# Index, weight, attribute and edge-term transfers of three and of two chunks joined into one each, in a five-stage graph network kernel

## The edit

The five slots become two parts, slots 0 to 2 and slots 3 and 4. One transfer of each kind loads a whole part once the last of its slots is free, and one transfer stores a part's edge terms. In the steady loop the loads are issued in steps 0 and 2 only, and after `spread_rows`, ahead of the store of that step. In the first turn of a pass both parts are loaded before anything else.

```diff
+    PART = [0, 0, 0, 1, 1]
+    PARTS = [(0, 3), (3, 2)]
-            def load(l, it, s):
-                k0 = it * (S * CH) + CH * s
-                sp.wait_ge(chunks_done, it * S + (NCH * l + s + 1))
+            def load(l, it, part):
+                s0, n = PARTS[part]
+                k0 = it * (S * CH) + CH * s0
+                sp.wait_ge(chunks_done, it * S + (NCH * l + s0 + n))
...
                     for to, a, _ in edge_words:
-                        sp.dma_start(to[:, s, :], e_view(a, k0)).then_inc(loaded[s], 16)
+                        sp.dma_start(to[:, some, :].rearrange("p s t -> p (s t)"), e_view(a, k0, n * CH)).then_inc(loaded[part], 16)
...
+            def store_term(it, part):
+                s0, n = PARTS[part]
+                k0 = it * (S * CH) + CH * s0
+                sp.wait_ge(term_ready, it * S + (s0 + n + 1))
+                sp.sem_inc(sp_steps, 1)
+                sp.dma_start(e_view(term_dram, k0, n * CH),
+                             term[:, s0:s0 + n, :].rearrange("p s t -> p (s t)")).then_inc(term_st[part], 16)
...
-                if l == 0:
-                    sp.wait_ge(term_ready, it * S + (s + 2))
-                    sp.dma_start(e_view(term_dram, k0), term[:, s, :]).then_inc(term_st[s], 16)
+                if l == 0 and s in (2, 4):
+                    store_term(it, PART[s])
...
+                load(l, 0, 0)
+                load(l, 0, 1)
                 for s in range(S):
-                    load(l, 0, s)
                     if l and s >= 2:
                         spread_rows(l, 0, s - 2)
...
                     for s in range(S):
-                        load(l, it, s)
                         if l:
                             if s >= 2:
                                 spread_rows(l, it, s - 2)
                             else:
                                 spread_rows(l, it - 1, s + S - 2)
+                        if s in (0, 2):
+                            load(l, it, s // 2)
                         if s >= LAG:
                             store(l, it, s - LAG)
                         else:
                             store(l, it - 1, s + S - LAG)
...
-                        pool.wait_ge(loaded[s], it * (16 * LOADS[l]) + (ld_base(l) + 16 * LOADS[l]))
+                        pool.wait_ge(loaded[PART[s]], it * (16 * LOADS[l]) + (ld_base(l) + 16 * LOADS[l]))
```

More of the change, by code:

```diff
@@ L255, in build_gnn @@
         na = sb("na", [P, 16, NJ])
-        loaded = [sem(f"loaded{s}") for s in range(S)]
+        loaded = [sem(f"loaded{k}") for k in range(2)]
         gathered = [sem(f"gathered{s}") for s in range(S)]
@@ L263, in build_gnn @@
         term_ready = sem("term_ready")
-        term_st = [sem(f"term_st{s}") for s in range(S)]
+        term_st = [sem(f"term_st{k}") for k in range(2)]
         pool_chunks = sem("pool_chunks")
@@ L288, in build_gnn, with e_view @@
         ev = {n: sem("ev_" + n) for n in EVENTS}
-        def e_view(a, k0):
-            return a.rearrange("(p t) -> p t", p=P)[:, bass.ds(k0, CH)]
+        def e_view(a, k0, n):
+            return a.rearrange("(p t) -> p t", p=P)[:, bass.ds(k0, n)]
         def gatv(s, l):
@@ L401, in _ @@
                 sp.sem_inc(sort_tiles, 1)
-            def load(l, it, s):
-                k0 = it * (S * CH) + CH * s
-                sp.wait_ge(chunks_done, it * S + (NCH * l + s + 1))
+            def load(l, it, part):
+                s0, n = PARTS[part]
+                k0 = it * (S * CH) + CH * s0
+                sp.wait_ge(chunks_done, it * S + (NCH * l + s0 + n))
                 sp.sem_inc(sp_steps, 1)
+                some = slice(s0, s0 + n)
                 edge_words = [(idx, src, W_SRC)]
@@ L410, in load @@
                 with sp.If(resort):
-                    of = rect[:, bass.ds(k0, CH), :]
+                    of = rect[:, bass.ds(k0, n * CH), :]
                     for to, _, k in edge_words:
                         o = of[:, :, k:k + 1]
-                        sp.dma_start(to[:, s, :].unsqueeze(2), o if to is wgt else o.bitcast(I32),
-                                     allow_slow_non_contiguous=True).then_inc(loaded[s], 16)
+                        sp.dma_start(to[:, some, :].rearrange("p s t -> p (s t)").unsqueeze(2), o if to is wgt else o.bitcast(I32),
+                                     allow_slow_non_contiguous=True).then_inc(loaded[part], 16)
@@ L416, in load @@
                     if l == 0:
-                        sp.dma_start(att[:, s, :].rearrange("p (t c) -> p t c", c=C), of[:, :, 0:C]).then_inc(loaded[s], 16)
+                        sp.dma_start(att[:, some, :].rearrange("p s (t c) -> p (s t) c", c=C), of[:, :, 0:C]).then_inc(loaded[part], 16)
                 with sp.Else():
                     for to, a, _ in edge_words:
-                        sp.dma_start(to[:, s, :], e_view(a, k0)).then_inc(loaded[s], 16)
+                        sp.dma_start(to[:, some, :].rearrange("p s t -> p (s t)"), e_view(a, k0, n * CH)).then_inc(loaded[part], 16)
@@ L421, in load @@
                     if l == 0:
-                        sp.dma_start(att[:, s, :].rearrange("p (t c) -> p t c", c=C),
-                                     attr.rearrange("(p t) c -> p t c", p=P)[:, bass.ds(k0, CH), :]).then_inc(loaded[s], 16)
+                        sp.dma_start(att[:, some, :].rearrange("p s (t c) -> p (s t) c", c=C),
+                                     attr.rearrange("(p t) c -> p t c", p=P)[:, bass.ds(k0, n * CH), :]).then_inc(loaded[part], 16)
                 if l == 4:
-                    sp.dma_start(term[:, s, :], e_view(term_dram, k0)).then_inc(loaded[s], 16)
+                    sp.dma_start(term[:, some, :].rearrange("p s t -> p (s t)"), e_view(term_dram, k0, n * CH)).then_inc(loaded[part], 16)
@@ L473, in _ @@
                 if l == 4:
-                    for s in range(S):
-                        sp.wait_ge(term_st[s], 16 * (IT + 1))
+                    for part in range(2):
+                        sp.wait_ge(term_st[part], 16 * (IT + 1))
+                load(l, 0, 0)
+                load(l, 0, 1)
                 for s in range(S):
-                    load(l, 0, s)
                     if l and s >= 2:
@@ L653, in turn_attributes @@
                 def turn_attributes(s):
-                    pe.wait_ge(loaded[s], it * (16 * LOADS[0]) + 16 * LOADS[0])
+                    pe.wait_ge(loaded[PART[s]], it * (16 * LOADS[0]) + 16 * LOADS[0])
                     for b in range(4):
@@ L815, in _ @@
                         if k == 0:
-                            act.wait_ge(term_st[s], it * 16 + 16)
+                            act.wait_ge(term_st[PART[s]], it * 16 + 16)
                             act.copy(term[:, s, :], PS[:, 6, 0:CH]).then_inc(term_ready, 1)
@@ L947, in _ @@
                 dve.sem_inc(stored[s], 16)
-                dve.sem_inc(term_st[s], 16)
+            for part in range(2):
+                dve.sem_inc(term_st[part], 16)
             D = big1[:, 0:TILES]
@@ L1113, in chunk_in @@
                 dve.wait_ge(gathered[s], it * (16 * (CH - PK[l])) + (ga_base(l) + 16 * (CH - PK[l])))
-                dve.wait_ge(loaded[s], it * (16 * LOADS[l]) + (ld_base(l) + 16 * LOADS[l]))
+                dve.wait_ge(loaded[PART[s]], it * (16 * LOADS[l]) + (ld_base(l) + 16 * LOADS[l]))
             def matrices(l, it, s, col, amid=None):
```

## What the kernel has to compute

```python
x = _layernorm(x + _L0_gnn_ref(x, edge_attr_16, W1, b1, W2, b2, root, edge_index))   # pass 0
x = _layernorm(x + _L1_gnn_ref(x, edge_index, edge_weight, W1, b1, W2, b2, 12500))   # passes 1 and 2
x = _layernorm(x + _L2_gnn_ref(x, deg_isqrt[:, None], relw, loopw, relemb, src, dst, edge_type_230))  # pass 3
x = _layernorm(x + _L3_gnn_ref(x, edge_attr_16, Ws, Wa, bases, comp, src, dst, edge_type_90))         # pass 4
# each layer: out[dst[e]] += f(x[src[e]], what belongs to edge e)
```

## Where the time went without the edit

| what | value |
|---|---|
| time, median of 3 | 19946.09 us |
| profiled execution: time / span | 19949.45 us / 19947.7 us |
| POOL, PE, DVE, ACT busy | 13477.2, 11678.3, 10332.3, 6712.6 us |
| chain that ended last | POOL 35%, PE 30%, issue 12%, DVE 8%, DVEq 6%, DMA 3%, SPq 1% |
| PE busy in 4600 to 8300 us (passes 1 and 2) | 3272.86 of 3700 us, granted clock 0.96 |
| PE busy in 10400 to 15300 us (mostly pass 3) | 1850.42 of 4900 us, granted clock 0.67 |
| POOL busy in 15300 to 19948 us (mostly pass 4) | 3339.34 of 4648 us |

### Its profile

One profiled execution on the slowest core, in us unless ns is written; L12 is line 12 of the kernel. 1 busy time (PEld: TensorE's weight loads), 2 busy tenths in 40 slices (PEclk: granted clock), 3 DMA queues, 4 the chain that ended last, 5 costly groups with the idle time before them and its releaser, 6 DMA issues.

```text
span 19947.7 us, 173433 instructions
## 1 busy us (share of the span) xinstructions
PE 11678.3 (59%) x54473; PEld 9455.1 (47%) x54473; DVE 10332.3 (52%) x11022; ACT 6712.6 (34%) x5442; POOL 13477.2 (68%) x13642
## 2 busy tenths in 40 slices
PE   5666666666999978999963333333333233333332
PEld 4555555554777756777743333333333233333332
DVE  6666666663333323333335555555555466666664
ACT  1111111113665544666533333333333122222221
POOL 6777777776666656666656555555555577777776
PEclk8888888888999998999986666666666555555555
DMA  1111111111111111111111111111111111111111
GB/s 31 25 25 25 25 25 25 25 24 38 47 47 47 47 37 42 47 47 47 47 38 29 31 31 30 33 30 31 31 30 31 32 47 47 45 47 47 45 47 33
DMA packets 820175, 725.19 MB, mean 36 GB/s; under 512 B 440043, under 2 KB 738619, under 8 KB 819369
## 3 DMA queue, kind: packets, MB, share of 16 engines
q1 hardware_dynamic: 384006, 583.04, 8.7%
q0 software_dynamic: 436000, 140.61, 6.2%
HBM read 556.23 MB, written 166.38 MB: 36 GB/s over the span
## 4 chain that ended last, share of the span: by engine, by line
POOL 35%; PE 30%; issue 12%; DVE 8%; DVEq 6%; ACTq 4%; DMA 3%; ACT 2%; SPq 1%; POOLq 0%
POOL deep L569 33%; PE PS L724 21%; PE PS L726 5%; PE PS L783 4%; DVEq L926 4%; DVE big L1132 3%; DMA wide<-edge_types 2%; POOL deep L578 2%; ACTq L884 2%; ACT deep L892 2%; ACTq L894 2%; DVE deep L1281 1%; DVEq L1104 1%; DVEq L1137 1%; DVE acc L1103 1%
## 5 line engine op out<-in xcount | busy, mean ns | idle before, releaser
L569 POOL DMA_INDIRECT deep<-table,idx x13125 | 12994.8, 990 | 6003.2 <-issue 3896.7
L724 PE MATMUL PS<-tparts,hot 125*128 125x400 f32 x20000 | 4331.9, 358 | 442.6 <-DVE deep L1281 268.8
L1132 DVE TENSOR_TENSOR big<-PS,deep 128x768 f32<-128x768 f32 (+4 forms) x2750 | 2985.6, 1086 | 2822.0 <-PE PS L783 2223.4
L724 PEld LDWEIGHTS PS<-tparts,hot 125*128 125x128 f32 x20000 | 3489.5, 188 | 949.0 <-issue 614.2
L783 PE MATMUL PS<-wx,hot 115*128 115x272 f32 x12500 | 1951.5, 319 | 3155.4 <-ACT hot L901 2936.9
L783 PEld LDWEIGHTS PS<-wx,hot 115*128 115x128 f32 x12500 | 1844.7, 216 | 3262.2 <-issue 2963.1
L783 PE MATMUL PS<-w,hot 90*128 90x256 f32 x6250 | 1517.8, 428 | 2660.7 <-DVE big L1132 2457.8
L892 ACT ACTIVATE deep<-wide,negrel 128x3200 bf16<-128x3200 bf16 x375 | 1096.8, 2956 | 5543.0 <-DMA wide<-edge_types 5542.7
L1281 DVE TENSOR_REDUCE deep<-PS 128x64 f32<-128x1600 f32 x750 | 1160.2, 1547 | 3439.2 <-PE PS L726 3414.0
L685 PE MATMUL PS<-w0b_sb,big 128*128 128x256 f32 x6250 | 1959.6, 466 | 1402.1 <-DVE big L1132 1364.1
L783 PEld LDWEIGHTS PS<-w,hot 90*128 90x128 f32 x6250 | 1371.0, 327 | 2807.4 <-DVE big L1132 2614.8
(11 more groups left out here) (268 smaller groups left out, 5878.5 us busy)
## 6 DMA issues: line engine op xcount, KB each, us to landing
deep<-table,idx POOLq DMA_INDIRECT x13125
wide<-edge_types SPq DMA_DIRECT2D x250, 800.0 KB, 4.1
wide<-pick_codes SPq DMA_DIRECT2D x250, 640.0 KB, 3.8
running<-msg SPq DMA_DIRECT2D x250, 212.5 KB, 2.0
running<-msg SPq DMA_DIRECT2D x250, 200.0 KB, 2.0
running<-msg SPq DMA_DIRECT2D x125, 400.0 KB, 2.7
wide<-in_edge_attr SPq DMA_DIRECT2D x125, 200.0 KB, 2.5
idx<-in_src SPq DMA_DIRECT2D x625, 12.5 KB, 1.7
```

The source lines that it names most:

```text
L569: pool.indirect_dma_start(g[:, j, 0:GW[l]], None, tab_dram[l][:, :], bass.IndirectOffsetOnAxis(ap=idx[:, s, j:j + 1], axis=0)).then_inc(ga ...
L724: pe.matmul(o, poneh[0:NQ, m, c], tparts[0:NQ, k, m * JC:m * JC + JC], start=m == 0 and k == 0, stop=False)
L1132: dve.tensor_tensor(products(j), matv(l, j, n), xs, ALU.mult).then_inc(mats_free, 1)
```

## On the chip

About level: a run takes 0.15% more time than it did.

The kernel after takes 19981.11 us, the kernel before 19949.62 us (medians of 40 runs each): a ratio of 1.0015, with a 95% interval of 1.0011 to 1.0020. It is slower by about 31 us, where 53 us less (56 won, 3 lost) were forecast.

A forecast was written before the change was run, and what follows sets the result against it. POOL's work was taken to bound passes 0 and 4, PE passes 1 and 2, and a loop through SP, ACT, PE and DVE pass 3. 19946 - 56 (earlier type rows) + 3 (larger first loads) = 19893 us, range 19855 to 19935.

The forecast's parts named there:

- 56 won, 3 lost: Whole kernel: 56 us off pass 3 from earlier type rows, about 3 us added by larger first loads over five passes.
- passes 0, 1, 2 and 4 would not change: POOL's own work sets passes 0 and 4, PE passes 1 and 2; fewer index transfers don't shorten 0 and 4.
- larger first loads: First loads over the five passes: being larger, they cost perhaps 3 us in all.
- the type rows lie on the path of pass 3: Pass 3 is a loop through SP, ACT, PE and DVE, with the type rows' transfer on its chain.
- in three of five steps they would be issued sooner by the time of the load: Pass 3: the index load, costing 0.85 us, leaves the gap between store and type rows in three of five steps.
- 75 chunks times 0.75 us: Pass 3: with 0.75 us left after remaining bookkeeping, 75 chunks come to 56 us off the time.
- The strongest way to the other side: Passes 0 and 4: POOL starves 3 us at each of 100 joined loads, about 20190 us; unlikely (slower: 0.07).

## Afterwards

### Why the prediction was wrong

The main cause of the measured outcome: in the fourth of the five passes (called pass 3) the transfer of the type rows (the edge types, broadcast to ScalarE), which is on the path, came to overlap with GpSimd's gathers right behind a store, and landed in 4.9 to 5.3 us on the mean in three of every five chunks instead of 4.1. That ate what their earlier issue gave, and made one of five chunks 0.8 us late. With the joined transfers kept and GpSimd held back until the rows had landed, the kernel took 19948.06 us against 19941.87 us for the kernel before beside it, no difference, and pass 3 fell from 5061.4 to 5035.4 us (5037.4 before the change).

Step by step, as the prediction took them:

- That passes 0, 1, 2 and 4 would not change was right: together they grew by 1.7 us. Start, end and the stretches between passes grew by 3.5 us, where 3 were forecast for larger first loads; no row stood behind the 3, so that they nearly agree is luck.
- That the type rows lie on the path of pass 3, and that in three of five steps they would be issued sooner by the time of the load, was right too: 0.78 us after VectorE's count of a chunk instead of 1.62 in two of five steps, 1.18 instead of 2.03 in a third, 0.85 us of gain where 0.75 were taken; the other two steps kept their time.
- The step that failed is that this gain would come off the time, 75 chunks times 0.75 us. It failed twice. First, the landing time was taken as fixed at about 4.1 us. It depends on what else is in flight. In the kernel before, GpSimd rested some 10 us ahead of each chunk for its index load, which was issued right beside the type rows, so gathers and rows hardly met. The two joined loads of a turn let it gather all five chunks of a turn without a pause, across the rows of the next chunks, and rest once for 47 to 51 us. Gathers across the rows alone, with GpSimd shifted in the kernel before, cost the rows 0.2 us; the store close ahead alone, with only the issue order changed, 0.3 us; both together 1.0 to 1.2 us in two of five chunks, and in a third 1.0 to 1.6 us in 13 of 23 turns and 0.2 to 0.3 us in the others.
- Second, even rows that do land sooner give nothing in this pass. With only the issue order changed, they were there 0.55 us sooner on the mean over the chunks, and the kernel took 19937.24 us against 19941.87, no difference. TensorE works in bursts, one run of matrix products a chunk; it rests 23 to 24 us between them and begins each at a granted clock of 0.50 (1.2 GHz). The clock rises to 1.00 inside the burst, at a moment that isn't tied to the burst's start: with the start 0.55 us sooner it came 5.6 us into the burst instead of 4.4 on the mean, 24 products ran at the low clock instead of 19, and the second group of tiles reached VectorE at the same time, 21.5 us after the count. With 200 idle products a chunk that keep the clock up until the burst, together with the earlier rows, the kernel took 19669.69 us and a chunk 38.56 us; with 176 and the same earlier rows, after which the clock had fallen again, 19956.13 us and 41.0 us.
- Late rows, on the other hand, do cost. In the late chunk of each turn the rows came about 7 us after the count instead of 5.7 in 13 of 23 turns; in 8 of these the clock rose so late in the burst that 27 or 28 products ran at the low level (before: 17 to 22), and those chunks took about 43.1 us instead of 40.9. The clock's rises show the same: from burst to burst they lie 41.0 us apart all through the kernel before, and in the kernel after the interval is 44.4 us in these 8 places, 27 us in all. The first turn was 2.8 us shorter than before, and that leaves about the 24 us that pass 3 lost. One burst of this kind, started at 12369.02 us, ran 6.37 us at a granted clock of 0.51:

```profile
12369.02:12375.39 6.37, 6.37 (x28) 6.37 (x29) 1.29 (x1) 5.87 (x5) 4.85 (x6) 0.51 0.07 6
12375.39:12384.00 8.61, 7.77 (x60) 7.34 (x59) 7.50 (x8) 0.00 (x0) 6.48 (x8) 1.00 0.07 7
```

- The strongest way to the other side was named as GpSimd starving in passes 0 and 4, for about 20190 us. That didn't happen: VectorE's waits for gathers there were 1361.7 and 1032.6 us in sum, against 1361.1 and 1030.2 before. The joined loads mattered through the time at which gathers run, and not through a lack of them.

What stays open: why the landing depends so finely on the spacing of store, gathers and rows (in the late chunk, gathers issued 0.1 to 0.2 us later against the rows went with 5.1 to 5.7 us instead of 4.3, with the store equally close ahead). And VectorE pauses 0.37 us longer at one place in one of five chunks in every kernel with joined loads, while those with one load a chunk have a pause of 0.18 us at another place instead; that has no cause found, but the kernel with GpSimd held back has the 0.37 us too and isn't slower.

### What to carry to other kernels

A wait on a load can be what keeps two streams of transfers apart. Before loads are joined or sent ahead, look at what the engine that waited will do in its new free time, and which transfer on the path it will meet. And where a loop has matrix bursts with long rests between them, look at the granted clock through the first products of a burst, not at its mean, before counting on an earlier start: if the clock rises inside the burst, time saved ahead of it may buy nothing, and keeping the clock up can be worth more than all of it (here 2.4 us a chunk, of which about 0.55 us are the earlier rows, which count only then).

### What the runs showed of the hardware that was not expected

- The loop of pass 3 takes 40.96 us a chunk on the mean, as long as from one rise of the granted clock to the next, in four kernels whose type rows were there 5.25, 5.55, 5.80 and 6.00 us after the count (with the order alone changed, with GpSimd held back, before, and with GpSimd's gathers shifted): 0.75 us of difference on the path, and none in the time.
- With 176 idle products a chunk TensorE rested 3.7 us on the mean ahead of a burst, and the granted clock was 0.50 at the start of all 110 bursts looked at; with 200 it rested 1.0 us, and the clock was 1.00 at the start of all 110. That was worth 286 us of 19956 (both with the type rows issued ahead of the loads).
- In the order of before, with 176 idle products and 4.3 us of rest on the mean, the clock was still at 1.00 at the start of 47 of 110 bursts and then fell inside them; a chunk took 40.96 us all the same.
- Idle products unrolled in the loop (950 instructions a turn) ran up to 3 us into the burst that they were to lead up to; 176 and 200 of them as a loop of eight did not.
